# A fused attention and expert block: routing moved up, a second table of tiles, a reordered drain

**Profile.** The page is one execution under the profiler, slowest core; times in us unless marked ns, Lnnn a source line. Parts: engine busy times, 40 slices in busy tenths (PEclk is TensorE's granted clock), DMA queues, the critical chain, the costliest instruction groups (busy, mean ns, idle before and its releaser), DMA issues.

```text
span 196.2 us, 4485 instructions
## 1 busy us (share of the span) xinstructions
PE 162.2 (83%) x1027; PEld 132.8 (68%) x1027; DVE 135.1 (69%) x474; ACT 119.3 (61%) x304; POOL 110.3 (56%) x161
## 2 busy tenths in 40 slices
PE   3889999998695627999399999999999999997400
PEld 1644858486594515778299898999989999996200
DVE  1777382768578745789546877778877888872495
ACT  5146859694543323367358888888887888886300
POOL 7242999986777767775323544445544555555410
PEclk9999999999757555699969999999999999999965
DMA  4995836897111124432221221212212541040045
GB/s 150 212 322 156 251 107 203 255 383 246 54 55 46 50 78 100 112 109 83 57 54 40 58 56 56 57 54 57 54 48 57 179 141 28 28 136 14 7 147 174
DMA packets 30383, 21.96 MB, mean 112 GB/s; under 512 B 3194, under 2 KB 29189, under 8 KB 30358
## 3 DMA queue, kind: packets, MB, share of 16 engines
q1 hardware_dynamic: 26502, 16.65, 29.7%
q0 software_dynamic: 2272, 4.24, 6.6%
q10 hardware_dynamic: 1584, 0.79, 1.3%
HBM read 15.78 MB, written 6.34 MB: 113 GB/s over the span
## 4 chain that ended last, share of the span: by engine, by line
PE 67%; DVE 8%; DMA 8%; issue 5%; POOL 4%; ACT 4%; SPq 2%; DVEq 0%; POOLq 0%
PE psum L1340 8%; PE psum L1090 5%; PE psum L1329 5%; PE psum L1092 5%; PE psum L1091 5%; PE psum L1319 5%; PE psum L1331 5%; PE psum L1330 5%; PE psum L1181 4%; PE psum L1310 4%; POOL xs_rows L533 4%; PE psum L1155 4%; PE psum L1236 2%; DMA wmod<-in_L_wmod_dram 2%; DMA xg<-xs_rows 2%
## 5 line engine op out<-in xcount | busy, mean ns | idle before, releaser
L549 POOL DMA_INDIRECT y_rows<-y,xg x39 | 44.4, 1138 | 52.5 <-ACT y L715 51.4
L533 POOL DMA_INDIRECT xs_rows<-rows,pos_i x32 | 31.3, 978 | 12.1 <-issue 8.2
L902 DVE TENSOR_TENSOR h2t<-psum,rec 128x512 f32<-128x512 f32 x39 | 27.0, 692 | 15.9 <-PE psum L1092 15.6
L1329 PE MATMUL psum<-rec,zt_hi 128*128 x78 | 25.8, 331 | 0.9 <-ACT psum L709 0.9
L1340 PE MATMUL psum<-rec,st 128*128 x156 | 24.4, 279 | 0.9 <-DVE y L1074 0.9
L475 POOL TENSOR_TENSOR rec<-raw,rec 128x256 fp32r<-128x256 f32 x32 | 22.0, 724 | 1.0 <-ACT rec L623 1.0
L738 ACT ACTIVATE ht<-psum 128x256 f32<-128x256 f32 x39 | 15.0, 385 | 11.4 <-PE psum L1331 11.1
L1331 PE MATMUL psum<-rec,zt_hi 128*128 x78 | 21.9, 281 | 0.0
L1330 PE MATMUL psum<-rec,zt_lo 128*128 x78 | 21.9, 281 | 0.0
L1340 PEld LDWEIGHTS psum<-rec,st 128*128 128x128 f32 x156 | 21.0, 193 | 1.3 <-issue 1.3
L1090 PE MATMUL psum<-rec,xt 128*128 x39 | 19.9, 509 | 1.1 <-DVE h2t L902 1.1
(11 more groups left out here) (192 smaller groups left out, 369.1 us busy)
## 6 DMA issues: line engine op xcount, KB each, us to landing
xg<-xs_rows SPq DMA_DIRECT2D x39, 65.0 KB, 1.9
raw<-in_L_ffn_w_dram SPq DMA_DIRECT2D x8, 256.0 KB, 4.6
raw<-in_L_ffn_wg_dram SPq DMA_DIRECT2D x4, 512.0 KB
rec<-in_L_ffn_b_dram SPq DMA_DIRECT2D x2, 1024.0 KB, 7.0
raw<-y_rows SPq DMA_DIRECT2D x3, 512.0 KB, 4.1
x<-in_L_attn_x_dram SPq DMA_DIRECT2D x4, 256.0 KB, 4.6
rec<-in_L_ffn_w_dram SPq DMA_DIRECT2D x2, 512.0 KB, 6.3
rec<-in_L_ffn_bg_dram SPq DMA_DIRECT2D x1, 1024.0 KB, 10.6
```

Source lines behind the costliest of these rows:

```text
L533: nc.gpsimd.indirect_dma_start(xs_rows, bass.IndirectOffsetOnAxis(pos_i[:, n:n + 1].bitcast(U32), axis=0), rows[:, b % 2, j, k], None).the ...
L549: nc.gpsimd.indirect_dma_start(y_rows, bass.IndirectOffsetOnAxis(xg[:, t % XR, AT_TO:AT_TO + 1].bitcast(U32), axis=0), y[:, t % YR], None, ...
L902: vec.tensor_tensor(x12[:], psum[:, UP], b12, ALU.add).then_inc(m_x12, 1)
L1329: mm(acc, hi, w_hi, start=False, stop=False, skip_group_check=True)
```

**Timings so far.**

| | before |
|---|---|
| time, median of 3 runs | 199.52 us (196.56 to 200.04) |
| profiled execution, its own time / its span | 197.97 us / 196.2 us |
| busy share of the span: PE, PEld, DVE, ACT, POOL | 83%, 68%, 69%, 61%, 56% |
| chain that ended last, by engine | PE 67%, DVE 8%, DMA 8%, issue 5%, POOL 4%, ACT 4% |
| TensorE's granted clock, tenths, slices 10 to 18 of 40 | 9 7 5 7 5 5 5 6 9 |
| 32 sends of rows (L533) on POOL | 31.3 us, 978 ns each |
| 32 subtractions of weights (L475) on POOL | 22.0 us, 724 ns each |

**Computes.**

```python
h = layernorm(x) * (1 + ca) + sa
# attention(h): causal, the maximum and the sum taken over a whole batch
q, k, v = h @ Wq + bq, h @ Wk + bk, h @ Wv + bv
scores = where(causal, q @ k.T / sqrt(128), -1e30)
e = exp(scores - scores.max(axis=(-2, -1)));  w = e / e.sum(axis=(-2, -1))
x = x + ga * (w @ v)
# experts(h): top 2 of 8
h = layernorm(x) * (1 + cb) + sb
logits = h @ gate_w + gate_b
topv, topi = top_k(logits, 2);  probs = softmax(topv)
for e in range(8):
    we = (probs * (topi == e)).sum(-1)
    x1, x2 = h @ w1[e] + b1[e], h @ w2[e] + b2[e]          # 128 -> 256
    s = silu((x1 * x2) @ wg[e] + bg[e])                    # 256 -> 256
    out += we * (s @ w3[e] + b3[e])                        # 256 -> 128
x = x + gb * out
```

**Change tried.** It acts in five places.

- GpSimd subtracts the first quarter of the weights ahead of the normalisation of batches 2 and 3; ScalarE's roundings of the weights are placed anew between its other work.
- The gate, the logits, the ranks and the positions of a batch stand earlier in each engine's order, in two halves on VectorE (`logits_begin`, `logits_end`); the gates of batches 2 and 3 go to another PSUM bank; the destinations of the next batch's rows are written in the middle of a batch's sends.
- A second table, `middle_tiles`, names eight more full tiles (9 to 16), out of batches 0 to 2; their loads wait for three batches. The table of the rest covers two stretches per expert, not three, and is worked out in nine parts, not four.
- SyncE reads the first tile's address ahead of its wait for the rows; the loads of the results of batches 0 and 1 stand behind the last tile's load.
- In the drain, the last tiles' `down` products alternate between two PSUM banks and run one step earlier, and ScalarE's order is written out.

```diff
     EARLY = (2 * T * K2 - E * (P - 1) + P - 1) // P
-    LATER = NT - EARLY
+    MIDDLE = (3 * T * K2 - E * (P - 1) + P - 1) // P
+    LATER = NT - MIDDLE
     XR, YR, HELD = 12, 6, 8
     NBIAS = 3 * F + D
     SCALE = 1.0 / float(D) ** 0.5
...
         XT, UP, ZT, G, ST, Y = 4, 1, 2, 5, 6, 0
 
-        TABLE_AT = (2, 3, 4, 6)
+        def y_in(t):
+
+            return UP if t in (NT - 3, NT - 1) else Y
+
+        TABLE_AT = (1, 2, 3, 4, 5, 6, 7, 9, 10)
         LAST_OF = [((b + 1) * T * K2 + E * (P - 1)) // P - 1 for b in range(B)]
-        LAST_OF[0] = LAST_OF[1]
+        LAST_OF[0] = LAST_OF[1] = LAST_OF[2]
         mixed = norms[:, :, :, :, :].rearrange("p a b j d -> p (a b) j d")
 
         block = ctx.enter_context(nc.Block())
...
+            at = sp.value_load(rb_a[0:1, 0:1], min_val=0, max_val=E * CAP)
             for b in range(2):
                 sp.wait_ge(routed[b], 16 * J * K2)
             for t in range(NT):
                 if t == EARLY:
+                    sp.wait_ge(middle_ready, 2)
+                    sp.wait_ge(routed[2], 16 * J * K2)
+                if t == XR:
                     sp.wait_ge(total_ready_i, 1)
                     for e in range(E):
                         end = sp.value_load(total_i[0:1, e:e + 1], min_val=0, max_val=E * CAP)
                         sp.dma_start(xs_rows[bass.ds(end, P)], pad[:]).then_inc(padded, 16)
+                if t == MIDDLE:
                     sp.wait_ge(te_ready, 2)
                     sp.wait_ge(spare_stored, 16)
                     sp.wait_ge(padded, 16 * E)
-                    for b in range(2, B):
-                        sp.wait_ge(routed[b], 16 * J * K2)
-                if t == LAST_OF[1] + 1 + XR:
-                    for b in range(2):
-                        load_y(b)
-                start = rb_a[0:1, t:t + 1] if t < EARLY else rb[0:1, t - EARLY:t - EARLY + 1]
-                at = sp.value_load(start, min_val=0, max_val=E * CAP)
+                    sp.wait_ge(routed[B - 1], 16 * J * K2)
+                if t >= 1:
+                    start = rb_a[0:1, t:t + 1] if t < MIDDLE else rb[0:1, t - MIDDLE:t - MIDDLE + 1]
+                    at = sp.value_load(start, min_val=0, max_val=E * CAP)
                 if t >= XR:
                     back = t - XR
                     sp.wait_ge(scattered[back % YR], 16 * (back // YR + 1))
                 sp.dma_start(xg[:, t % XR], xs_rows[bass.ds(at, P)]).then_inc(xg_loaded[t % XR], 16)
 
-            load_y(2)
-            load_y(B - 1)
...
-            refine1(2, B, 3)
-            normalise1(2)
-            normalise1(3)
 
             def row_to(b):
                 if b >= 2:
...
                 pool.wait_ge(h2_ready, b + 1)
                 pool.wait_ge(row_to_ready, b + 1)
                 for j in range(J):
+                    if j == 2 and 1 <= b < B - 1:
+                        row_to(b + 1)
                     for k in range(K2):
                         n = (b * J + j) * K2 + k
                         nc.gpsimd.indirect_dma_start(
                             xs_rows, bass.IndirectOffsetOnAxis(pos_i[:, n:n + 1].bitcast(U32), axis=0),
                             rows[:, b % 2, j, k], None).then_inc(routed[b], 16)
 
+            weights_lo(0)
+            refine1(2, B, 3)
+            normalise1(2)
+            normalise1(3)
             for b in range(2):
                 row_to(b)
-            for n in range(2 * NCH):
+            for n in range(1, 2 * NCH):
                 weights_lo(n)
-            send(0)
-            send(1)
-            for b in range(2, B):
-                row_to(b)
+            for b in range(B):
                 send(b)
 
             for t in range(NT):
...
             guess1(1, 2, 2)
             qk_round(0, 0)
             qk_round(0, 1)
+            weights_hi(0)
             ht_take(1)
             guess1(2, B, 3)
-            weights_hi(0)
-            for b in range(B + 2):
-                if 2 <= b <= B:
+            weights_hi(1)
+            for b in range(B + 1):
+                if b == 2:
+                    weights_hi(7)
+                if b >= 2:
                     h2t_take(b - 2)
-                if 1 <= b <= B:
+                if b >= 1:
                     guess2(b - 1)
+                if b == 1:
+                    weights_hi(4)
                 if b + 1 < B:
                     qk_round(b + 1, 0)
                     qk_round(b + 1, 1)
-                if b == 2:
-                    weights_hi(6)
                 if b < B:
                     exps(b)
+                if b == 0:
+                    weights_hi(2)
                 if b + 2 < B:
                     ht_take(b + 2)
-                for n in ((1, 2, 3), (4,), (7,), (), (), ())[b]:
-                    weights_hi(n)
-                if 1 <= b < B:
+                if b == 0:
+                    weights_hi(3)
+                if b == 1:
+                    weights_hi(5)
+                if b >= 2:
+                    h2_take(b - 2)
+                    gap_exp(b - 2)
+                if b >= 1:
                     normalise2(b - 1)
                 if b == 1:
-                    weights_hi(5)
-                if b >= 2:
-                    h2_take(b - 2)
-                if b == B:
-                    h2t_take(B - 1)
-                if b == B + 1:
-                    xt_round(0)
-                    xt_round(1)
-                if b >= 2:
-                    gap_exp(b - 2)
+                    weights_hi(6)
+            h2t_take(B - 1)
+            xt_round(0)
+            h2_take(B - 1)
+            xt_round(1)
+            gap_exp(B - 1)
             nc.scalar.preload_act_table_set("silu_and_others")
 
             def bias_g(t):
...
-                    act.wait_ge(m_g_ps, i - 1)
-                    ac(s, psum[:, G, 0:F], ACT.Silu).then_inc(m_s, 1)
-                if i >= NT:
-                    weight(i - 4)
+                    silu(i - 2)
+
+            act.wait_ge(m_s, NT - 1)
+            bias_g(NT - 1)
+            weight(NT - 4)
+            st_take(NT - 2)
+            weight(NT - 3)
+            silu(NT - 1)
+            st_take(NT - 1)
+            weight(NT - 2)
+            weight(NT - 1)
 
             for b in range(B - 1):
                 act.wait_ge(out_ready, b + 1)
...
-            def logits_take(b):
+            def logits_begin(b):
                 dve.wait_ge(logits_ps_ready, b + 1)
                 blocks = slice(b * J, b * J + J)
-                vec.tensor_tensor(logits[:, blocks], psum[:, 7, 0:J * E].rearrange("p (j e) -> p j e", e=E),
+                vec.tensor_tensor(logits[:, blocks], psum[:, gate_in(b), 0:J * E].rearrange("p (j e) -> p j e", e=E),
                                   gate_b[:].unsqueeze(1).to_broadcast([P, J, E]), ALU.add).then_inc(logits_ready, 1)
                 dve.wait_ge(logits_ready, b + 1)
                 for n in range(b * J, b * J + J):
                     ins = vec.max(topv[:, n], logits[:, n])
                 done(ins)
+                vec.tensor_tensor(gap[:, blocks], topv[:, blocks, 1], topv[:, blocks, 0], ALU.subtract) \
+                    .then_inc(gap_ready, 1)
                 for n in range(b * J, b * J + J):
                     ins = vec.max_index(topi[:, n], topv[:, n], logits[:, n])
-                done(ins)
+                ins.then_inc(topi_ready, 1)
+
+            def logits_end(b):
+                blocks = slice(b * J, b * J + J)
+                dve.wait_ge(topi_ready, b + 1)
                 done(vec.tensor_copy(topf[:, blocks], topi[:, blocks, 0:K2]))
                 if b == 0:
                     dve.wait_ge(iota_ready, 1)
...
-            def first_tiles():
-
-                cmp, at, te_n, rb_n = te_cmp[:, 0:EARLY], te_at[:, 0:EARLY], te_f[:, 0:EARLY], rb_f[:, 0:EARLY]
+            def first_tiles_begin():
+
+                cmp, te_n = te_cmp[:, 0:EARLY], te_f[:, 0:EARLY]
                 done(vec.tensor_scalar(full_i[:], cnt_i[:, 0], 7, None, ALU.arith_shift_right))
                 done(vec.tensor_copy(full_f[:], full_i[:]))
                 done(vec.tensor_tensor_scan(full_to[:], ones[:, 0:E], full_f[:], 0.0, ALU.mult, ALU.add))
                 done(vec.tensor_tensor(cmp, iota_f[0:1, 0:EARLY].unsqueeze(2).to_broadcast([1, EARLY, E]),
                                        full_to[0:1].unsqueeze(1).to_broadcast([1, EARLY, E]), ALU.is_ge))
-                vec.tensor_tensor(room[:], full_f[:], full_to[:], ALU.subtract)
-                done(vec.tensor_reduce(te_n, cmp, AX_X, ALU.add))
+                vec.tensor_tensor(room[:], full_f[:], full_to[:], ALU.subtract).then_inc(cmp_ready, 1)
+                vec.tensor_reduce(te_n, cmp, AX_X, ALU.add).then_inc(cmp_ready, 1)
+
+            def first_tiles_end():
+
+                cmp, at, te_n, rb_n = te_cmp[:, 0:EARLY], te_at[:, 0:EARLY], te_f[:, 0:EARLY], rb_f[:, 0:EARLY]
+                dve.wait_ge(cmp_ready, 2)
```

(227 more changed lines are left out.)

37 lines of the change are left out of this document (23 added, 14 removed).

**Predicted.** GpSimd was taken as the bound ahead of the tile loop, TensorE from there. Loop start 4.2 us, stall 5.2 us, table and drain 0.6 us: 10 us off 199.5 gives 189.5 us, range 186.5 to 193.5.

**Outcome.** Faster: a run takes 3.3% less time than it did.

The changed kernel takes 191.31 us (median of 4 runs, 190.66 to 191.46) against 199.29 us before (median of 4 runs, 196.56 to 200.04), so the medians differ by 8.0 us. Two of the four runs before (199.52 and 200.04 us) count as slow runs and are left out of the ratio, which compares means of 191.2 and 197.8 us, 6.6 us apart: 0.967, 95% interval 0.956 to 0.978. So the kernel is faster by over 2%. The profiled execution took 191.38 us with a span of 189.6 us, 6.6 us less than the span before (its execution took 197.97 us).

What follows compares the result with a forecast made beforehand.

Steps and rivals of the forecast that it cites:

- The stall in the loop: Tile loop at tile 9, waiting for batch 3 and the table: 5.4 us lost, 5.2 us of it to return.
- GpSimd's first send 3.3 us earlier: Ahead of the loop: weights subtracted in GpSimd's idle stretch bring the first send and all behind it some 3.3 us earlier.
- The first tile's address read ahead of the landing: Just ahead of the loop: address read before the rows land instead of after, given 0.9 us.
- The loop 4.2 us earlier: Start of the tile loop: about 4.2 us earlier, from the earlier sends and the earlier address read.
- VectorE's longer tables: VectorE ahead of batch 3's logits: some 5 us of tables, which should just fit before the first rows arrive.
- Drain and spread table: Later table steps spread out but not fewer, drain at the end only reordered: together 0.6 us gained.
- The way to the other side: Ahead of the loop: weight copies and VectorE table delay its start 5 us, stall stays: about 204.5 us; slower 0.02.

Runs made afterwards that it cites:

- Two fixes: Changed kernel with first tiles' rows ahead of batch 3's logits and the subtraction of the two best logits behind the members: 188.70 us together.

**Why the prediction was right in its sum and wrong in its parts.**

The prediction was 189.5 us with a range of 186.5 to 193.5 us; the time is 191.31 us. The main cause of the gain is the stall that went: the second table of eight tiles keeps the loop running where a load had held it, which gives 5.03 of the 6.6 us by which the traced executions differ. The drain gives the other 1.7 us, and the loop's start nothing.

- **The stall in the loop (5.2 us predicted): right.** Three steps that took 12.61 us before take 7.58 us, so 5.03 us returned. With the second table alone taken out the three steps took 12.68 us again and the kernel 194.43 us, 3.1 us more. That run also shows what tile 9 had waited for: not the rows of batch 3, whose last send started at 86.98 us, but the last part of the table, which VectorE ended at 93.93 us, ahead of a load at 94.79 us. The prediction had named both. What it counted as lost time was not all waiting: TensorE stood for some 3.7 us, and the rest is the lower clock behind the pause, granted 0.50 from 100 to 102 us before and 1.00 in the same stretch after.
- **GpSimd's first send 3.3 us earlier: failed, by the wait; it came 1.38 us earlier.** GpSimd did end its subtractions 3.3 us earlier (46.36 us before, 43.06 us after). But the prediction took GpSimd for the bound and in effect kept the lag from there to the first send, 1.69 us; it became 3.61 us. In both kernels GpSimd stood idle in this lag until VectorE had finished the routing of batch 0. From the start of batch 0's logits to the first send it took 5.95 us before and 5.81 us after, and these logits started only 1.24 us earlier (42.10 us before, 40.86 us after). In the changed kernel 1.60 us of that was one subtraction on VectorE that takes 0.17 us for the next batch; it ended within 0.03 us of GpSimd's last subtraction. With this one instruction put back further on, the lag was 2.94 us.
- **The first tile's address read ahead of the landing, 0.9 us: right.** From the landing of the last of the 16 sends to the first tile's load it took 1.05 us before (69.77 to 70.82 us) and 0.22 us after (68.47 to 68.69 us).
- **The loop 4.2 us earlier, the sum of these two: failed; it did not start earlier at all (second step at 77.03 us, before 76.95 us).** The first rows were turned at 71.20 us, before at 72.77 us, but the step that VectorE's longer tables "should just fit before the first rows arrive" was wrong: VectorE was at the logits of batch 3 until 72.90 us. They started at 70.42 us, before at 68.55 us. The strongest suspect, the 3.1 us of the second table ahead of them, accounts for little: moved into the loop, it gave 0.66 us at the second step and no time, since the gate of batch 3 came through only at 69.7 us anyway. By the traces that gate is late because batch 3's rows are normalised later (65.86 us, before 64.53 us): the change moved this from VectorE (1.12 us) to ScalarE (1.65 us), and the figures that it needs from VectorE come behind batch 2's logits now (64.18 us, before 63.38 us). Neither the list of changes nor the prediction names this move, and no run put it back. What was tried is the order behind it: with the first tiles' rows taken ahead of the second half of these logits, the way from the start of the logits to the second step fell from 6.61 to 5.29 us, and the kernel took 188.68 us.
- **Drain and spread table, 0.6 us: mis-sized.** The drain alone gave 1.70 us in the trace, from VectorE's last sum to the last scatter (10.85 to 9.15 us); with the old drain put back it was 10.83 us again, and the time 0.95 us longer.
- **That the time came near is in part luck.** Of the 10 us forecast the traces show 6.6 us: over 4 us too much at the start and 0.2 us at the stall stand against 1.1 us too little at the end. Almost half of the missing 3.4 us is hidden by the base: the 10 us were taken off a median of 199.5 us, while the execution that was traced took 197.97 us.
- **The way to the other side** (weight copies on ScalarE holding up the exponentials, the table delaying batch 3 by 5 us) did not come: each batch's attention came out within 0.5 us of where it had been, and without the second table batch 3's logits started 0.7 us earlier, not 5.

What stays open: with the second table taken out the last 29 steps of the loop took 1.0 us less, for which no cause was tried; what the later normalisation of batch 3 costs was not run; the kernel with the subtraction of the two best logits put back took 189.62 us, 1.7 us less than the changed kernel, but by the trace the 0.67 us that it gained ahead of the first send were lost again on the way to batch 3's logits, so where the rest comes from is not shown; and of the gain of the turned order 1.3 of 2.6 us is shown in the trace, the rest stood ahead of the edit in that run.

**What to carry to other kernels.**

When work on one engine is moved earlier, follow the chain behind it event by event: what had overlapped with the moved work becomes a lag behind it, and the next engine in order may be busy with something that used to be done by then. A load that waits for a table is cured by a smaller table that can be made earlier, even at 3.1 us of arithmetic, if that arithmetic stands where the engine would have waited anyway. Two fixes that help alone need not add: here the second one shortened one wait and lengthened another. Try them together before counting both.

**What the runs showed of the hardware that was not expected.**

A short instruction of VectorE can stand for as long as GpSimd works through several of its own. In the changed kernel a 128x4 subtraction on VectorE took 1.60 us where it otherwise takes 0.17 us, while GpSimd's subtractions of 128x256 elements ran back to back at 0.69 us each (28 in 19.21 us). With this subtraction put back further on, a conversion of 128x8 elements took 0.96 us in its place. Each ended 0.03 us behind GpSimd's last subtraction. Maxima with one input, reductions and operations with one input from PSUM ran at their usual length beside them.

It is not always so. In the kernel before, three operations of VectorE with two inputs in SBUF ran beside the same subtractions, which lasted until 46.36 us:

```profile
43.68 0.70 DVE L829 TENSOR_TENSOR chosen<-iota_f,topf 128x64 f32<-128x64 f32 x1
44.42 0.62 DVE L832 TENSOR_TENSOR member<-chosen 128x32 bf16<-128x32 f32 x1
...
45.21 0.48 DVE L838 TENSOR_TENSOR gap<-topv 128x4 f32<-128x4 f32 x1
```

For the next batch they took 0.23, 0.19 and 0.15 us, so they were held as well, but each for less than one of GpSimd's. What decides between the two cases no run here shows.

The Trainium skill, page "SBUF — State Buffer", section "Who interferes with whom", says that VectorE and GpSimd share a pair of ports as an exclusive lock, and that a VectorE instruction with two SBUF inputs, or a copy or conversion in a two-port mode, contends with GpSimd. The held operations with two inputs in SBUF agree with that; in which mode the conversion ran, no run here shows. The page has the lock held for one instruction, while in the changed kernel the hold of 1.43 us is about two of GpSimd's (1.38 us).
